# Edge count: bounds of a range by chunks of 125 edges, passes of 8 chunks, and a source's tile by one division and rounding

### What does this kernel compute?

```
_s = randint((20000,), 0, 1250); _d = randint((20000,), 0, 1250)
src = concatenate([_s, _d, arange(1250)])
dst = concatenate([_d, _s, arange(1250)])
order = argsort(dst, stable=True); src = src[order]; dst = dst[order]
...
neigh = segment_sum(h[src], dst, num_segments=n) * inv_deg
h = h @ Ws_self[l] + neigh @ Ws_neigh[l] + bs[l]
...
```

### What was edited?

The first and last position that meet a window are kept by chunks (0 to 329) and not by rows (0 to 109): a row's least and greatest code are taken for each of its three chunks, and the marks are made for 3 x 25 pairs and reduced over the three. A pass of the window loop has 8 chunks and not 9, and the number of passes is that of the chunks over 8, rounded up. The ring of `code_hot` has 8 places and not 9. A source's tile is source / 125 minus 62/125, rounded by adding and subtracting a large number, in place of nine comparisons that are added up.

```diff
@@ -35,9 +35,9 @@
 SUPERS = 110
 SUB = 3
 CHUNKS = SUPERS * SUB
-STRIDE = 3
-PAD = (STRIDE - 1) * SUB
-SPARE = STRIDE * SUB
+STRIDE = 8
+PAD = STRIDE - 1
+SPARE = STRIDE
...
-        self.code_hot = sb("code_hot", [P, STRIDE * SUB, W], BF16)
+        self.code_hot = sb("code_hot", [P, STRIDE, W], BF16)
         self.zeros = sb("zeros", [P, P], BF16)
-        self.marks = sb("marks", [SUPERS, 6, WINDOWS], F32)
-        self.few = sb("few", [128, 8], F32)
+        self.marks = sb("marks", [SUPERS, 3, WINDOWS], F32)
+        self.meets = sb("meets", [SUPERS, 2, SUB, WINDOWS], F32)
+        self.few = sb("few", [128, 18], F32)
         self.line = sb("line", [1, 6, WINDOWS], F32)
         self.bounds = sb("bounds", [1, 2, WINDOWS], I32)
 
@@ -111,16 +112,17 @@
     nc = c.nc
     srcf, dstf, tile, local = (m.f[:, k, :] for k in range(4))
     code = dstf
-    least, most, rowno, up, down = (m.few[0:SUPERS, k:k + 1] for k in range(5))
-    wbase, low, high, meets = (m.marks[:, k, :] for k in range(4))
-    marks = m.marks[:, 4:6, :].rearrange("p a w -> p (a w)")
-    ends = m.few[0:2 * WINDOWS, 5:6]
+    least, most, number, up, down = (m.few[0:SUPERS, SUB * k:SUB * k + SUB] for k in range(5))
+    wbase = m.marks[:, 0, :].unsqueeze(1).to_broadcast([SUPERS, SUB, WINDOWS])
+    meets, side = (m.meets[:, k] for k in range(2))
+    marks = m.marks[:, 1:3, :].rearrange("p a w -> p (a w)")
+    ends = m.few[0:2 * WINDOWS, 15:16]
+    wide = lambda x: x.unsqueeze(2).to_broadcast([SUPERS, SUB, WINDOWS])
     last, first, rows, before, bases, ones = (m.line[:, k, :] for k in range(6))
     loaded_x, loaded_e, const, iota, step, turned, maxed = map(c.semaphore, (
         "loaded_x", "loaded_e", "const", "iota", "step", "turned", "maxed"))
-    LOCAL, CODE = 2 + (T - 1) + 1, 2 + (T - 1) + 2
-    MARKS = CODE + 2 + 7
-    CHUNKED = MARKS + 6
+    LOCAL, CODE = 2 + 2 + 1, 2 + 2 + 2
+    MARKS = CODE + 2 + 10
     with nc.Block() as block:
         @block.sync
         def _(sp):
@@ -134,9 +136,9 @@
         def _(pool):
             nc.gpsimd.memset(c.ident[:], 0.0).then_inc(const, 1)
             nc.gpsimd.memset(c.ones[:], 1.0).then_inc(const, 1)
-            nc.gpsimd.iota(wbase, [[W, WINDOWS]], base=0, channel_multiplier=0,
+            nc.gpsimd.iota(m.marks[:, 0, :], [[W, WINDOWS]], base=0, channel_multiplier=0,
                            allow_small_or_imprecise_dtypes=True).then_inc(const, 1)
-            nc.gpsimd.iota(rowno, [[0, 1]], base=0, channel_multiplier=1,
+            nc.gpsimd.iota(number, [[1, SUB]], base=0, channel_multiplier=SUB,
                            allow_small_or_imprecise_dtypes=True).then_inc(const, 1)
             pool.wait_ge(const, 4)
             nc.gpsimd.affine_select(out=c.ident[:], in_=c.ident[:], compare_op=ALU.not_equal, fill=1.0, base=0,
@@ -154,22 +156,25 @@
             link(nc.vector.tensor_copy(srcf, m.ends[:, 0, :]))
             link(nc.vector.tensor_copy(dstf, m.ends[:, 1, :]))
 
-            link(nc.vector.tensor_scalar(tile, srcf, float(P), None, ALU.is_ge))
-            for j in range(2, T):
-                link(nc.vector.scalar_tensor_tensor(tile, srcf, float(P * j), tile, ALU.is_ge, ALU.add))
+            link(nc.vector.tensor_scalar(tile, srcf, 1.0 / P, -float(P // 2) / P, ALU.mult, ALU.add))
+            link(nc.vector.tensor_scalar(tile, tile, float(3 * 2 ** 22), float(-3 * 2 ** 22), ALU.add, ALU.add))
             link(nc.vector.scalar_tensor_tensor(local, tile, float(-P), srcf, ALU.mult, ALU.add))
             link(nc.vector.scalar_tensor_tensor(code, dstf, float(T), tile, ALU.mult, ALU.add))
-            link(nc.vector.tensor_reduce(most, code, AX.X, ALU.max))
-            link(nc.vector.tensor_reduce(least, code, AX.X, ALU.min))
+            chunks = code.rearrange("p (j e) -> p j e", j=SUB)
+            link(nc.vector.tensor_reduce(most, chunks, AX.X, ALU.max))
+            link(nc.vector.tensor_reduce(least, chunks, AX.X, ALU.min))
             v.wait_ge(const, 5)
 
-            link(nc.vector.tensor_scalar(low, wbase, most, None, ALU.is_le))
-            link(nc.vector.tensor_scalar(high, wbase, float(W - 1), least, ALU.add, ALU.is_ge))
-            link(nc.vector.tensor_tensor(meets, low, high, ALU.mult))
-            link(nc.vector.tensor_scalar(up, rowno, 1.0, None, ALU.add))
-            link(nc.vector.tensor_scalar(down, rowno, -1.0, float(SUPERS), ALU.mult, ALU.add))
-            link(nc.vector.tensor_scalar(marks[:, 0:WINDOWS], meets, up, None, ALU.mult))
-            link(nc.vector.tensor_scalar(marks[:, WINDOWS:], meets, down, None, ALU.mult))
+            link(nc.vector.tensor_scalar(least, least, float(1 - W), None, ALU.add))
+            link(nc.vector.tensor_scalar(up, number, 1.0, None, ALU.add))
+            link(nc.vector.tensor_scalar(down, number, -1.0, float(CHUNKS), ALU.mult, ALU.add))
+            link(nc.vector.tensor_tensor(meets, wbase, wide(most), ALU.is_le))
+            link(nc.vector.tensor_tensor(side, wbase, wide(least), ALU.is_ge))
+            link(nc.vector.tensor_tensor(meets, meets, side, ALU.mult))
+            link(nc.vector.tensor_tensor(side, meets, wide(up), ALU.mult))
+            link(nc.vector.tensor_reduce(marks[:, 0:WINDOWS], side.rearrange("p j w -> p w j"), AX.X, ALU.max))
+            link(nc.vector.tensor_tensor(side, meets, wide(down), ALU.mult))
+            link(nc.vector.tensor_reduce(marks[:, WINDOWS:], side.rearrange("p j w -> p w j"), AX.X, ALU.max))
             v.wait_ge(turned, 6)
             for k in range(6):
                 to = (m.lcol if k < 3 else m.gcol)[:, 0:CHUNKS].rearrange("p (s j) -> p s j", j=SUB)
@@ -181,12 +186,12 @@
             link(nc.vector.tensor_copy(m.line[:, 0:2, :].rearrange("p a w -> p (a w)"), c.ps[0:1, 7, 0:2 * WINDOWS]))
 
             link(nc.vector.tensor_scalar(last, last, 1.0, None, ALU.max))
-            link(nc.vector.tensor_scalar(first, first, -1.0, float(SUPERS), ALU.mult, ALU.add))
+            link(nc.vector.tensor_scalar(first, first, -1.0, float(CHUNKS), ALU.mult, ALU.add))
             link(nc.vector.scalar_tensor_tensor(first, last, -1.0, first, ALU.add, ALU.min))
             link(nc.vector.tensor_tensor(rows, last, first, ALU.subtract))
 
 
-            link(nc.vector.tensor_scalar(rows, rows, 1.0, 1.0 / STRIDE, ALU.add, ALU.mult))
+            link(nc.vector.tensor_scalar(rows, rows, (STRIDE - 1) / 2, 1.0 / STRIDE, ALU.add, ALU.mult))
             link(nc.vector.tensor_scalar(rows, rows, float(2 ** 23), float(-2 ** 23), ALU.add, ALU.add))
             link(nc.vector.tensor_scalar(rows, rows, float(STRIDE), None, ALU.mult))
             link(nc.vector.tensor_tensor(last, first, rows, ALU.add))
@@ -194,9 +199,9 @@
 
 
             link(nc.vector.tensor_tensor(before, before, last, ALU.subtract))
-            link(nc.vector.tensor_scalar(m.bounds[:, 1, :], before, float(SUB), float(CHUNKS), ALU.mult, ALU.add))
+            link(nc.vector.tensor_scalar(m.bounds[:, 1, :], before, float(CHUNKS), None, ALU.add))
             link(nc.vector.scalar_tensor_tensor(bases, first, 512.0, last, ALU.mult, ALU.add))
-            link(nc.vector.tensor_scalar(m.bounds[:, 0, :], bases, float(SUB), None, ALU.mult))
+            link(nc.vector.tensor_copy(m.bounds[:, 0, :], bases))
 
         @block.tensor
         def _(pe):
@@ -226,7 +231,7 @@
     def bounds(engine, w):
         both = engine.value_load(m.bounds[0:1, 0, w:w + 1], min_val=0, max_val=512 * CHUNKS - 1)
         made = engine.value_load(m.bounds[0:1, 1, w:w + 1], min_val=0, max_val=(CHUNKS + PAD) * (WINDOWS + 1))
-        return (engine.snap(both >> 9).with_bounds(min_val=0, max_val=CHUNKS - SUB), engine.snap(both & 511).with_bounds(min_val=SUB, max_val=CHUNKS + PAD), made)
+        return (engine.snap(both >> 9).with_bounds(min_val=0, max_val=CHUNKS - 1), engine.snap(both & 511).with_bounds(min_val=1, max_val=CHUNKS + PAD), made)
 
     with nc.Block() as block:
         @block.gpsimd
@@ -246,8 +251,8 @@
                                         ALU.is_equal).then_inc(fronted, 1)
             for w in range(WINDOWS):
                 first, end, made = bounds(v, w)
-                with v.Fori(first, end, STRIDE * SUB) as r:
-                    for j in range(STRIDE * SUB):
+                with v.Fori(first, end, STRIDE) as r:
+                    for j in range(STRIDE):
 
                         v.wait_ge(used, made + r + (j + 1))
 
@@ -261,7 +266,7 @@
 
         @block.tensor
         def _(pe):
-            pe.sem_inc(used, STRIDE * SUB + CHUNKS)
+            pe.sem_inc(used, STRIDE + CHUNKS)
             pe.sem_inc(hot, CHUNKS)
             pe.sem_inc(local_pool, FRONT)
             pe.sem_inc(local_act, FRONT)
@@ -275,8 +280,8 @@
                     pe.wait_ge(local, end)
                 out = c.ps[0:P, w % 8, 0:W]
                 nc.tensor.matmul(out, m.zeros[:], m.local_hot[:, 0:W // P, :], start=True, stop=False)
-                with pe.Fori(first, end, STRIDE * SUB) as r:
```

(3 more changed lines are left out.)

### What did one profiled run look like?

How to read it: one execution, slowest core, us unless ns; L and a number is a source line. 1 busy time by engine, 2 the same in 40 slices (tenths; PEclk the granted TensorE clock), 3 DMA queues, 4 the chain that set the end, 5 groups by cost and what they waited for, 6 DMA issues and landing times. The chain is left out here.

```text
span 1696.8 us, 21421 instructions
## 1 busy us (share of the span) xinstructions
PE 1517.0 (89%) x7082; PEld 1214.2 (72%) x7082; DVE 842.4 (50%) x1591; ACT 562.3 (33%) x1088; POOL 469.1 (28%) x470
## 2 busy tenths in 40 slices
PE   3778789989999997896998898999998999979996
PEld 1344488769989886774676675689887978658775
DVE  7888655564322335325456543254445243355464
ACT  4830221331110200443555552433331322143431
POOL 5999100221120100243112210221210500027364
PEclk9999999999999998997999999999999999979998
DMA  2042210240010001206230002401000100033667
GB/s 69 4 79 38 77 53 1 67 131 25 1 56 1 0 1 50 87 1 149 74 112 25 25 1 51 111 29 47 26 1 8 50 26 1 1 98 97 184 105 158
DMA packets 88681, 89.91 MB, mean 53 GB/s; under 512 B 47158, under 2 KB 59320, under 8 KB 88457
## 3 DMA queue, kind: packets, MB, share of 16 engines
q1 hardware_dynamic: 81222, 80.42, 16.5%
q0 software_dynamic: 7360, 8.17, 3.0%
HBM read 53.84 MB, written 30.77 MB: 50 GB/s over the span
## 5 line engine op out<-in xcount | busy, mean ns | idle before, releaser
L1705 PE MATMUL ps<-mix_split,mix_hid 128*125 128x512 f32 (+1 forms) x780 | 186.7, 398 | 4.4 <-DVE routed_y L2492 4.4
L1705 PE MATMUL ps<-graph_w,graph_xt 128*125 128x512 f32 x720 | 176.9, 404 | 10.3 <-PEq L82 5.8
L1705 PEld LDWEIGHTS ps<-mix_split,mix_hid 128*125 128x125 f32 (+1 forms) x780 | 145.6, 188 | 40.4 <-DVE routed_y L2492 5.7
L1705 PEld LDWEIGHTS ps<-graph_w,graph_xt 128*125 128x125 f32 x720 | 136.3, 191 | 44.7 <-issue 6.0
L237 POOL TENSOR_SCALAR local_hot<-iota,lcol 125x125 bf16<-125x125 int16 x228 | 153.7, 694 | 17.7 <-POOLq L124 17.7
L254 DVE TENSOR_SCALAR code_hot<-iota,gcol 125x500 bf16<-125x500 int16 x450 | 144.9, 394 | 22.0 <-PE ps L281 21.3
L1705 PE MATMUL ps<-mix_y,mix_split 128*128 128x416 f32 (+1 forms) x792 | 152.9, 352 | 1.2 <-ACT routed_spare L2364 1.2
L1705 PEld LDWEIGHTS ps<-mix_y,mix_split 128*128 128x128 f32 x792 | 148.3, 188 | 4.0 <-ACT routed_spare L2364 1.6
L1513 PE MATMUL ps<-attention_probs,attention_v 125*128 125x250 f32 (+3 forms) x352 | 130.5, 454 | 0.5
L281 PE MATMUL ps<-code_hot,local_hot 125*125 125x500 bf16 x450 | 120.0, 409 | 5.0 <-DVE code_hot L254 4.2
L281 PEld LDWEIGHTS ps<-code_hot,local_hot 125*125 x450 | 61.7, 137 | 63.0 <-issue 28.5
(11 more groups left out here) (403 smaller groups left out, 2473.7 us busy)
## 6 DMA issues: line engine op xcount, KB each, us to landing
mix_raw<-in_L_ffn_W SPq DMA_DIRECT2D x16, 512.0 KB
mix_raw<-in_L_ffn_w SPq DMA_DIRECT2D x16, 512.0 KB, 5.2
adj<-counts SPq DMA_DIRECT2D x25, 218.8 KB
adj<-turned_counts SPq DMA_DIRECT2D x1, 5468.8 KB
sorted_rows<-attention_empty SPq DMA_DIRECT2D x10, 521.0 KB
routed_taken<-sorted_rows SPq DMA_DIRECT2D x5, 1042.0 KB, 5.2
turned_counts<-graph_other SPq DMA_DIRECT2D x20, 218.8 KB
first_nat<-in_L_gnn_Ws_neigh SPq DMA_DIRECT2D x3, 1024.0 KB
```

Source lines behind the costliest of these rows:

```text
L1705: ins = nc.tensor.matmul(ps, l, r, start=(k == 0), stop=(k == len(pairs) - 1))
```

### What were the times without the change?

| what | value |
|---|---|
| median of 3 runs | 1702.24 us |
| the profiled execution, its own time | 1698.58 us |
| its span | 1696.8 us |
| mean granted TensorE clock | 0.96 |
| TensorE matmul busy | 1517.0 us, 89% of the span |
| VectorE, ScalarE, GpSimd busy | 842.4, 562.3, 469.1 us |
| L281, the matmuls of the edge count | 450, 120.0 us busy |
| L254, `code_hot` on VectorE | 450, 144.9 us busy |
| L237, `local_hot` on GpSimd | 228, 153.7 us busy |

### What was expected?

VectorE's dependent chain was taken to bound the code stage, TensorE the window loop, with a wait for ScalarE at window 8. Savings of 3.5 + 8.5 = 12 us from 1702.2 gave 1690 us, 8 times in 10 between 1685 and 1697.

### Did it help?

The kernel needs nearly the same time, 0.46% less.

| | before | changed |
|---|---|---|
| median, 20 runs each | 1700.67 us | 1692.89 us |
| lowest to highest | 1695.46 to 1705.88 | 1685.61 to 1702.45 |
| ratio, 95% interval | | 0.9954 (0.9943 to 0.9965) |
| profiled execution, span | 1696.8 us | 1692.3 us |
| first matmul of window 0 | 28.84 | 25.34 |

What follows compares the result with a forecast made beforehand.

Steps and rivals of the forecast that it cites:

- The code stage gives 3.5 us net.: Edge count's code stage, VectorE's dependent chain: the tile saves 4.2 us, the bounds' extra steps give 0.7 us back.
- Every window takes two passes of eight; 0.5 us goes from a period of 6.5.: Edge count's window loop, paced by TensorE: 14 or 15 chunks touched per window, 400 matmuls instead of 450.
- The first eight windows' gain turns into a wait, since window 8 needs ScalarE's first counts.: Window loop: 4 us from eight windows become a wait; 17 windows from window 8 on give 8.5 us.
- The later stages start behind a barrier and should move whole.: Stages after the edge count: they should start earlier by the full 12 us and pass it on to the total time.

### Why the prediction missed part: the count gained what was forecast, the later stages did not follow

The forecast was 1690 us, 12 us under before, with a range of 1685 to 1697. Measured were 1692.89 us and 7.8 us less. The range held it and the direction was right; the gain was two thirds of the forecast. That the time itself came within 3 us is in part luck: the forecast started from 1702.24 us, the median of three runs of the kernel before, and over twenty runs that kernel takes 1.6 us less.

- **"The code stage gives 3.5 us net."** Right: window 0 of the count started at 25.34 us and not at 28.84. The new tile took 0.75 us (5.12 to 5.87) where the nine comparisons took 5.0, and the bounds cost 0.8 us more. The new tile alone, in the kernel before, brought window 0 forward by 4.0 us and the stage after the count by 4.6.
- **"Every window takes two passes of eight; 0.5 us goes from a period of 6.5."** Right: 400 matmuls for the 25 windows (ranges of 500 codes), and 6.06 us from one window to the next. From window 8 to the next stage 110.3 us passed and not 118.4: 8.1 us, 8.5 forecast.
- **"The first eight windows' gain turns into a wait, since window 8 needs ScalarE's first counts."** Right: TensorE stood idle for 5.6 us there, 4.5 more than between other windows (4 forecast), and window 8 started 3.62 us earlier, hardly more than the 3.5 of the code stage. With the new passes alone and the old tile, window 8 began at 83.42 us, later than before, in spite of shorter passes. With ScalarE's counts of three windows moved ahead of its row moments the wait was gone, and the count ended 2.0 us earlier than in the changed kernel; part of the rest went into two late window starts, behind which the granted clock was 0.69 and 0.71.
- **"The later stages start behind a barrier and should move whole."** This step failed. The forecast put the loss of the later stages at nothing. The count ended 11.7 us earlier, but the whole time fell by 7.8 us only, so the later stages, with the same work, gave back 3.9. In a second set of runs, both kernels on one chip, the changed kernel's later stages took 1501.9 us and those of before 1496.3, 5.7 us less.

The main cause of the measured outcome: 3.5 us from the code stage and 8.1 us from 17 shorter windows make the gain of the count, and 4 to 6 us of it are given back later. Part of that give-back is settled. The change shortens TensorE's program, and in all five profiles with the shorter program TensorE pauses for 1.6 to 2.5 us after the third of twenty transposes in the second layer. With as many dummy instructions put in as the change had taken out, or half as many, the pause is gone, and the stretch around it takes 113.0 us as before, not 114.8 to 117.4. So the pause and what follows it cost 1.8 to 4.4 us. It isn't a matter of arriving earlier: delaying the changed kernel's first window by 1.0 us with an idle step kept both the pause and the loss (4.7 us), and the kernel before, delayed by 1.6 us, lost nothing. That the pause is a wait for code to be loaded is a guess: in one profile a packet of the instruction queue moved 0.2 us ahead of it, but such packets move as close to the transposes of kernels that don't pause.

The other part is TensorE's clock, and it stays open why. The same 36 matmuls of the expert gate, behind the same wait of 2.4 us, took 6.96 us at a granted clock of 1.00 before and 8.53 us at 0.80 after. That place and the matmuls ahead of it cost 2.0 to 2.5 us in each of the eight profiles with the new tile, the new passes or both, and nothing in the two without either. The new tile alone, which leaves TensorE's program as it is, is enough for it. In an attention stage the clock went the other way: it was 0.72 before and 1.00 after, and six of the seven profiles with the new passes gained 1.6 us there. Within one kernel such falls make most of the spread of the runs: 1685.6 us at a mean clock of 0.962 and 1702.5 us at 0.950. With the program's length put back, the 36 matmuls still took 8.50 us and the later stages 2.8 us more than before (2 us either way), so this part doesn't go with the pause.

### What carries over to other kernels?

Ask of each saving ahead of a wait which engine ends that wait and whether it moves too: here the shorter passes of eight windows of 25 bought nothing, because the engine that frees their banks had fixed work first. And "behind a barrier, so it moves whole" holds for the work, not for the time: unrolled code that gets shorter can bring a pause of 2 us into a later stage, and a wait of some microseconds may or may not cost it its clock. For a gain of half a per cent, compare the untouched stages in the two traces too, over several runs, and widen the range by what they vary.

### What did the runs show of the hardware?

- TensorE can stand for 1.6 to 2.5 us in the middle of a run of transposes, with nothing that the profile shows to wait for (five of ten profiles). Fifty or a hundred instructions more, some 1440 us earlier, take it away.
- The granted clock behind a wait isn't a function of that wait alone: 1.00 and 0.80 were seen behind the same 2.37 us, and 0.72 and 1.00 behind the same 1.58 us.
- Multiply-add and rounding by a large constant cost 0.36 us a step on 110 x 375 numbers in f32; a comparison with a running sum (scalar_tensor_tensor) costs 0.55 us. The same kind of step on two tiles (tensor_tensor) costs 0.24 us on 75 elements and 0.18 us on 25: three times the elements cost a third more at that size.
